# Attention steps of TensorE taken two at a time, and the softmax quotient one step earlier

**Trace summary.** How to read it: one execution, slowest core, us unless ns; L and a number is a source line. 1 busy time by engine, 2 the same in 40 slices (tenths; PEclk the granted TensorE clock), 3 DMA queues, 4 the chain that set the end, 5 groups by cost and what they waited for, 6 DMA issues and landing times.

```text
span 1412.7 us, 39727 instructions; the slowest of 8 cores (1394.8 to 1412.7 us)
## 1 busy us (share of the span) xinstructions
PE 1254.2 (89%) x14115; PEld 710.8 (50%) x14115; DVE 848.3 (60%) x1834; ACT 1196.5 (85%) x1313; POOL 151.8 (11%) x186
## 2 busy tenths in 40 slices
PE   1799897888798888988999999999999999989996
PEld 1354454444465455555556555555555555544553
DVE  4878578757556566667764766466466456262334
ACT  3788788887788788999999999999999999897981
POOL 2100100013333100000020010021010000110000
PEclk9999999999899899999999999999999999988999
DMA  9642821118879423222336554385364340236657
GB/s 225 194 137 88 89 52 39 46 41 173 197 201 191 68 43 54 42 43 43 84 95 86 87 65 72 69 121 83 65 101 69 59 69 13 65 91 235 198 178 245
DMA packets 145531, 145.45 MB, mean 103 GB/s; under 512 B 74343, under 2 KB 116327, under 8 KB 144864
## 3 DMA queue, kind: packets, MB, share of 16 engines
q0 software_dynamic: 78096, 51.10, 25.8%
q1 hardware_dynamic: 66240, 89.15, 21.0%
q10 hardware_dynamic: 1008, 2.67, 0.6%
HBM read 136.77 MB, written 46.79 MB: 130 GB/s over the span
## 4 chain that ended last, share of the span: by engine, by line
PE 63%; DVE 15%; ACT 9%; issue 8%; DMA 3%; DVEq 1%; another core or an unknown queue 0%; ACTq 0%; SPq 0%; POOL 0%; POOLq 0%
PE PS L813 17%; ACT pt L1611 7%; PE PA L828 7%; PE PB L828 6%; PE PG L714 5%; PE PG L699 4%; PE PG L500 4%; PE PG L465 3%; PE PS L761 3%; PE PG L444 3%; PE PG L608 2%; DVE r_q L854 2%; PE PG L454 1%; PE PB L761 1%; PE PA L761 1%
## 5 line engine op out<-in xcount | busy, mean ns | idle before, releaser
L1611 ACT ACTIVATE pt<-PS 128x1024 bf16<-128x1024 f32 x1024 | 1012.3, 1027 | 136.0 <-PE PS L813 90.4
L813 PE MATMUL PS<-qt,kt 64*128 64x512 bf16 x2048 | 410.1, 396 | 47.6 <-ACT pt L1611 42.2
L828 PEld LDWEIGHTS PA<-vt,pt 128*128 128x128 bf16 x4096 | 242.9, 99 | 209.9 <-issue 79.4
L828 PE MATMUL PA<-vt,pt 128*128 128x65 bf16 x4096 | 299.1, 196 | 15.3 <-DVE oq L922 15.2
L828 PE MATMUL PB<-vt,pt 128*128 128x65 bf16 x4096 | 297.2, 195 | 1.1 <-issue 0.6
L828 PEld LDWEIGHTS PB<-vt,pt 128*128 128x128 bf16 x4096 | 198.6, 99 | 2.5 <-issue 0.7
L813 PEld LDWEIGHTS PS<-qt,kt 64*128 64x128 bf16 x2048 | 103.1, 93 | 119.1 <-issue 70.8
L854 DVE CAST r_q<-PG 128x512 bf16<-128x512 f32 x112 | 77.2, 689 | 123.9 <-PE PG L444 57.8
L465 PE MATMUL PG<-wv,ckv 128*128 128x128 bf16 x1024 | 81.2, 225 | 3.0 <-DVE vt L897 2.4
L444 PE MATMUL PG<-ckv,wk 128*128 128x512 bf16 x256 | 78.4, 391 | 3.8 <-DVE r_q L854 3.8
L714 PE MATMUL PG<-FA 128*128 128x512 bf16 x256 | 77.7, 384 | 1.9 <-DVE FA L1279 1.9
(11 more groups left out here) (236 smaller groups left out, 1443.2 us busy)
## 6 DMA issues: line engine op xcount, KB each, us to landing
FA<-x SPq DMA_DIRECT2D x32, 512.0 KB, 4.9
bb<-x SPq DMA_DIRECT2D x32, 256.0 KB
sg_scr<-bb SPq DMA_DIRECT2D x32, 256.0 KB
a_scr<-bb SPq DMA_DIRECT2D x32, 256.0 KB
mt_scr<-FA SPq DMA_DIRECT2D x32, 256.0 KB
FA<-fw POOLq DMA_DIRECT2D x32, 256.0 KB, 5.8
FA<-fw POOLq DMA_DIRECT2D x8, 1024.0 KB, 12.7
FA<-sg_scr SPq DMA_DIRECT2D x16, 512.0 KB, 4.9
```

What stands on the lines that cost most here:

```text
L813: m = e.matmul(sb_[:, h * 512:(h + 1) * 512], kt[64 * h:64 * h + 64, p % 2, kc * 128:(kc + 1) * 128], qt[64 * h:64 * h + 64, p % 2, qb * 5 ...
L828: m = e.matmul((PA, PB)[h][:, c * 128:c * 128 + 65], pt[:, i % RING, h * 512 + c * 128:h * 512 + (c + 1) * 128], vt[:, p % 2, kc, h * VW:h ...
L1611: e.activation(pt[:, i % RING, :], s_bank(i), AF.Exp, scale=0.125).then_inc(sem["a_ex"], 1)
```

**Timings so far.**

- time, median of 3 (lowest to highest): 1417.6 us (1416.68 to 1425.43)
- the profiled execution: 1414.53 us, span 1412.7 us
- cores of the profiled execution, spans: 1394.8 to 1412.7 us
- granted TensorE clock of the cores: 0.962 to 0.971
- TensorE products busy: 1254.2 us, 89%
- ScalarE busy: 1196.5 us, 85%
- VectorE busy: 848.3 us, 60%
- exponentials of the steps (L1611): 1024, busy 1012.3 us

**Reference program.**

```python
x = L0_attn_x                                   # (4, 4096, 1024)
xn = _layernorm(x)
s = attention(xn)     # layer norm, low-rank q/k/v, rope, 16 heads of 64, softmax over all 4096 keys, w_out, residual
g = silu(ffn(xn))     # router takes 511 rows of 4096; masked attention, w1/gelu/w2 on them; the other rows pass through
x = x + s * g

# inside attention(), per head:
scores = jnp.einsum('bhqd,bhkd->bhqk', q, k) * scale
attn = jax.nn.softmax(scores, axis=-1)
out = jnp.einsum('bhqk,bhkd->bhqd', attn, v)
```

**Change tried.** TensorE's loop goes over blocks of two steps. Before, each step did the values of the step before, the score two steps ahead, and one side turn (at the second step of a unit the values came last). After it, a block does two scores, the side turn of its first step, the values of both its steps, and the side turn of its second step; in the first block of a unit both side turns stand ahead of the values. On VectorE the quotient of a unit stands in the last step of the unit, ahead of that step's side work, and no longer at the start of the next unit. No arithmetic is changed.

```diff
@@ tensor_prog
-        for i in range(NS):
-            if i % NKC != 1 and i:
-                tensor_values(e, i - 1)
-            if i + 2 < NS:
-                tensor_scores(e, i + 2)
+        for i in range(0, NS, 2):
+            tensor_scores(e, i + 2)
+            tensor_scores(e, i + 3)
             side.step(i)
-            if i % NKC == 1:
-                tensor_values(e, i - 1)
-        tensor_values(e, NS - 1)
+            if i % NKC == 0:
+                side.step(i + 1)
+            tensor_values(e, i)
+            tensor_values(e, i + 1)
+            if i % NKC:
+                side.step(i + 1)
         side.finish()
 
     def tensor_scores(e, i):
+        if i >= NS:
+            return
@@ vector_prog
         for i in range(NS):
             u, kc = divmod(i, NKC)
-            if u and kc == 0:
-                quotient(u - 1)
             for k in range(4):
                 if base_at(i, k + 1) is not None:
                     base(base_at(i, k + 1), k)
             rest_part()
+            if kc == NKC - 1:
+                quotient(u)
             side.step(i)
-        quotient(NU - 1)
         side.finish()
```

**After the run.** The kernel now needs 2.2% more time.

| | before | after |
|---|---|---|
| time, median of the runs of that comparison | 1421.51 us (4 runs, 1416.68 to 1432.44) | 1457.66 us (4 runs, 1449.52 to 1472.69) |
| ratio, 95% interval | 1 | 1.0224 [1.013, 1.0319] |
| span of the profiled execution | 1412.7 us | 1452.7 us |
| granted TensorE clock of the cores | 0.962 to 0.971 | 0.961 to 0.968 |
| TensorE products busy | 1254.2 us, 89% | 1199.1 us, 83% |

What follows compares the result with a forecast made beforehand. TensorE was taken as the limit, just ahead of ScalarE. 1417.6 + 28 (ScalarE's other work) - 28 (10 low clock, 10 steady block, 8 earlier quotient) gave about 1418 us, range 1388 to 1450.

Steps and rivals of the forecast that it cites:

- ScalarE's other work: Between a block's two exponentials: 32 base-part tanh add 13 us; FFN exponentials and tanh, half badly placed, about 15 us.
- what TensorE saves: In full blocks of two steps, half the array-shape changes go, 0.10 us each: 2.00 us of TensorE instead of 2.20.
- the chain that eats it: From exponential's end through second score, side turns, values, next score and two exponentials: 4.47 us over two blocks, cancelling the saving.
- the gains set against it: Three savings, at low clock, in steady blocks and from quotients, together 28 us off the time.
- stretches at a low clock: Where the clock is low and TensorE limits by far, the change gains some 10 us.
- a steady block wins a little: In stretches where a steady block gains slightly, 10 us off in all.
- the earlier quotient: Quotients on VectorE start earlier and have one more side turn to hide behind: 8 us off.
- no change: Whole kernel: about 1418 us against 1417.6; chance of staying within 1%, 0.36.

**Why the prediction was wrong.**

A step is one pair of heads on 128 keys, a block two steps; a side turn is a small piece of TensorE's other products.

**Main cause.** The kernel became 2.2% slower because the two scores of a block stand side by side with only two score buffers in PSUM. The second score waits for the second exponential of the block before; behind it TensorE has two side turns and two steps' values to do before the next score, and until that score ScalarE has no more than two exponentials to run. So whatever else ScalarE does between the two exponentials stops TensorE. TensorE's wait for exponentials at the scores rose from 42.2 to 136.1 us, ScalarE's wait for scores from 90.4 to 174.1 us. Moving one side turn between the two scores, and nothing else, brought the time from 1457.66 back to 1428.87 us (ratio to before 1.0095 [1.0064, 1.0126] instead of 1.0224 [1.013, 1.0319]) and TensorE's wait to 64.0 us.

Where the time went can be counted in the traces, as step i does the same work in both kernels. The time of each block after, less that of the same two steps before, sums to 38.4 us from the first score to the last (mean of the eight cores). ScalarE's other work is above all 96 instructions: 32 exponentials and 32 tanh of the FFN, 32 tanh of the base part. Of these 67, on average, stand between the two exponentials of a block. The block whose second score waits behind such an instruction and the two after it make 176 blocks, and they hold 37.0 us of the loss; the other 335 hold 1.5 us.

**Right: what TensorE saves.** The forecast put a full block at 2.00 us of TensorE instead of 2.20, for two changes of array shape saved at 0.10 us each. With half of the exponentials' columns left out, so that ScalarE limits nothing, a block took 2.01 us and two steps of the old order 2.20, and the new order was 43 us faster (1356.46 against 1399.35). The Trainium skill, page TensorEngine Tiling (Array Packing), section Key Properties, says that a change of tiling mode drains the engine; that these two runs show about 0.1 us lost at each change between the half-row scores and whole-row products agrees with it.

**Right: the chain that eats it.** The forecast held that end of exponential, second score, two side turns and two steps' values, next score, two exponentials would make 4.47 us over two blocks and cancel the saving. Measured in the changed kernel: 4.41 us for two blocks (2.35 and 2.06) against 4.40 before.

**Right in kind, too small in size: ScalarE's other work.** The forecast charged 28 us for the tanh and FFN exponentials that fall between the two exponentials of a block: 13 for the base part, and 15 for the FFN with half of its 64 in the bad place, 0.4 to 0.5 us each. By the count above the 67 cost 37 us, 0.55 each. With all of that work moved behind the second exponential the time was 1435.0 us, against 1456.41 and 1466.53 us for the changed kernel beside it, 20 to 39 us less, and the 38.4 us of the count became 9.7. Single places cost more than the mean: an FFN exponential of 1.05 us made a block of 3.36 us next to one of 2.00, 0.95 us more than the 4.41 of two undisturbed blocks.

**Wrong: the gains set against it.** The forecast then took off 28 us, 10 for stretches at a low clock, 10 for "a steady block wins a little" and 8 for the earlier quotient, and came to no change. This step failed: together the three gave nothing that can be seen.
- The steady block wins nothing: 4.41 against 4.40 us. The forecast's own chain, 4.47, had already said so, and the 10 us contradicted it.
- The low clock gave nothing that can be seen: from 460 to 540 us, granted clock 0.89 in both traces, 59 exponentials were done before and 56 after. The saving is there only when the exponentials are short: with half of their columns left out, the new order did 380 from 140 to 620 us (granted clock 0.93) and the old one 364.
- The quotient: with it put back the kernel took 1462.97 us, ratio 1.0307 [1.0262, 1.0352] beside 1.0224 [1.013, 1.0319]. By the count of blocks its loss against the kernel before was 39.6 us instead of 38.4, about 1 us and not 8; TensorE's wait for it at the values, 15.2 us before, was 15.3 after.

In the forecast's own terms: 37 us instead of 28 for ScalarE's other work, and about nothing instead of 28 against it. With that work moved out of the middle, and the 28 us for it gone, the gains should have shown as a time near 1390 us. The time was 1435.0 us, still 1.0117 [1.0029, 1.0206] of the kernel before.

**What the forecast left out: there is no slack for uneven steps either.** Side turns differ in length. In the kernel before, light turns let ScalarE run five exponentials in 4.68 us, 0.94 each, and the scores then came every 0.91 us:

```profile
696.18 4.68 ACT L1611 ACTIVATE pt<-PS 128x1024 bf16<-128x1024 f32 x5
697.36 0.39 PE L813 MATMUL PS<-qt,kt 64*128 64x512 bf16 x2 [0.28 <-ACT pt L1611]
698.27 0.39 PE L813 MATMUL PS<-qt,kt 64*128 64x512 bf16 x2
699.19 0.39 PE L813 MATMUL PS<-qt,kt 64*128 64x512 bf16 x2
```

In the kernel after, with a light turn in one block and full ones around it, both engines wait in turn:

```profile
691.87 3.77 ACT L1613 ACTIVATE pt<-PS 128x1024 bf16<-128x1024 f32 x4 [0.66 <-PE PS L816]
693.96 0.39 PE L816 MATMUL PS<-qt,kt 64*128 64x512 bf16 x2 [0.45 <-ACT pt L1613]
696.29 1.02 ACT L1613 ACTIVATE pt<-PS 128x1024 bf16<-128x1024 f32 x1 [0.65 <-PE PS L816]
```

ScalarE needs 3.77 us for four exponentials and then idles 0.65 us, so four steps take 4.42. By itself this is small: the 335 blocks away from ScalarE's other work lost 1.5 us in all. How the 9.7 us that remain with that work moved, and the 0.95% that remains with one side turn between the scores, split between such turns, late values and what ScalarE's other work still costs was not separated and stays open.

**What to carry to other kernels.**

Before pairing steps of a two-engine pipeline, write down the chain from a buffer's release through the pair back to the next release, and count the slack that each engine keeps, not only the busy time that it saves. With two buffers, a consumer that needs 0.94 to 1.02 us a step and a producer that needs 1.00 to 1.10, two adjacent fills use up all the slack, and any other instruction of the consumer between the two then stops the producer: here 0.55 us each on average, for instructions of 0.63 to 1.06 us. Fill the place between the two with independent work, which here brought the loss from 2.2% to 1.0%, or have more buffers before pairing (this was not tried).

**What the runs showed of the hardware.**

A change between the half-row score products and whole-row products costs about 0.1 us of TensorE each way: with half of the exponentials' columns left out, a block took 2.01 us with two changes and 2.20 with four, all other products the same. The exponential of 1024 columns takes 1.02 us alone and 0.94 us each in one run of five (4.68 us; another took 4.96); with 512 columns a single one takes 0.60 us, so half the columns cost 59% of the time.
